# Time-mix stage of a two-layer model: the second mixed projection and the reciprocal change their places

## The diff under test

In TensorE's program the projection m = 1 of tile s comes directly behind m = 0, ahead of the out-projection of tile s - 2 and of the turned denominators of tile s - 1. In VectorE's program the reciprocal of tile s - 1 comes behind the moments of tile s + 2. No operation is added or taken away.

```diff
@@ VectorE, phase1
                 if live(s - 1):
                     decayed_sums(s - 1)
-                    reciprocals(s - 1)
                 if s < NT:
                     stats_ahead(s + 2)
+                if live(s - 1):
+                    reciprocals(s - 1)
                 if live(s - 2):
@@ TensorE, phase1
                     mixed(s, par, 0, (0, 1, 2))
+                    mixed(s, par, 1, (0, 1, 2))
                 if live(s - 2) and s <= NT:
                     first_out(s - 2, par)
                 if live(t):
                     turned_denominators(t)
-                if live(s):
-                    mixed(s, par, 1, (0, 1, 2))
                 if live(s):
                     norm, u = ahead_of(s + 1)
                     norm_turn(pe, norm, u, 1 - par, 0)
```

## What the kernel has to compute

```python
x_prev = jnp.pad(x, ((0, 0), (1, 0), (0, 0)))[:, :-1]
k = (x * mix_k + x_prev * (1.0 - mix_k)) @ Wk.T
v = (x * mix_v + x_prev * (1.0 - mix_v)) @ Wv.T
r = sigmoid((x * mix_r + x_prev * (1.0 - mix_r)) @ Wr.T)
# for every token, with decayed sums sa, sb over the earlier ones:
num = sa + exp(u + k) * v
den = sb + maximum(exp(u + k).sum(-1), 1e-6)
sa, sb = ew * sa + exp(k) * v, ew * sb + exp(k).sum(-1)
x = x + (r * num / den) @ Wo.T        # x is normalised (LayerNorm) before k, v and r
```

## The kernel as it stood

| | |
|---|---|
| time, median of 3 runs | 390.21 us (390.12 to 390.9) |
| the profiled execution | 389.63 us, span 387.7 us on its slowest core |
| busy in the span | PE 363.0 us (94%), DVE 295.3 us (76%), ACT 247.4 us (64%), POOL 182.1 us (47%) |
| time from 45 to 52 us | PE 7.00 us of 7.00, DVE 5.80, ACT 5.57, POOL 4.70 |
| time from 66 to 73 us | PE 5.47 us of 7.00, DVE 6.79, ACT 4.56, POOL 3.49 |
| granted TensorE clock, 17 to 80 us | 1.00 |

### Profiler output for the unedited kernel

How to read it: one execution, slowest core, us unless ns; L and a number is a source line. 1 busy time by engine, 2 the same in 40 slices (tenths; PEclk the granted TensorE clock), 3 DMA queues, 4 the chain that set the end, 5 groups by cost and what they waited for, 6 DMA issues and landing times.

```text
span 387.7 us, 8310 instructions; the slowest of 8 cores (385.4 to 387.7 us)
## 1 busy us (share of the span) xinstructions
PE 363.0 (94%) x3019; PEld 263.9 (68%) x3019; DVE 295.3 (76%) x828; ACT 247.4 (64%) x437; POOL 182.1 (47%) x230
## 2 busy tenths in 40 slices
PE   3799999799989989999999999999999989999995
PEld 2567777488878845656666566666666555988885
DVE  3678789989896367787778877788676887688884
ACT  3588878744333557867768677686777776444453
POOL 1285766523320928377676876766556301100006
PEclk9999999999999989999999999999999999999999
DMA  6992000000000000000000000000000000000000
GB/s 162 273 329 84 0 3 1 2 0 2 2 2 0 2 0 2 1 2 2 3 2 3 3 0 2 2 3 2 0 3 2 2 0 2 2 3 1 3 0 27
DMA packets 3751, 8.97 MB, mean 23 GB/s; under 512 B 352, under 2 KB 2272, under 8 KB 3456
## 3 DMA queue, kind: packets, MB, share of 16 engines
q1 hardware_dynamic: 3712, 8.45, 7.2%
HBM read 8.19 MB, written 0.26 MB: 22 GB/s over the span
## 4 chain that ended last, share of the span: by engine, by line
PE 65%; DVE 22%; issue 5%; POOL 2%; DMA 2%; ACT 2%; SPq 0%; POOLq 0%; DVEq 0%
PE ps L1489 12%; PE ps L1459 9%; PE ps L1554 9%; PE ps L1614 5%; PE ps L1599 5%; PE ps L1320 4%; DVE probs L1103 4%; PE ps L1321 4%; DVE probs L1110 4%; PE ps L1481 3%; DVE fh L1020 2%; PE ps L413 2%; DVE stats L342 2%; PE ps L1580 2%; DVE xn L380 2%
## 5 line engine op out<-in xcount | busy, mean ns | idle before, releaser
L1103 DVE SCALAR_TENSOR_TENSOR probs<-ps,cst 128x1024 f32<-128x1024 f32 x64 | 77.8, 1216 | 31.3 <-PE ps L1489 31.3
L579 POOL TENSOR_TENSOR dense<-dense,cst 128x512 f32<-128x512 f32 x48 | 61.1, 1275 | 61.8 <-ACT dense L856 61.6
L788 ACT ACTIVATE probs<-probs 128x1024 f32<-128x1024 f32 x64 | 67.7, 1058 | 22.1 <-DVE probs L1103 22.0
L1489 PE MATMUL ps<-dense 32*128 32x256 f32 (+1 forms) x512 | 64.1, 521 | 1.5 <-DVE probs L1103 1.1
L1554 PE MATMUL ps<-probs,vx 128*32 128x256 f32 (+1 forms) x1024 | 52.4, 331 | 1.9 <-ACT oT L870 0.9
L1489 PEld LDWEIGHTS ps<-dense 32*128 32x128 f32 x512 | 36.5, 185 | 24.2 <-PE ps L1489 11.1
L1459 PE MATMUL ps<-ax,wqkv 128*128 128x256 f32 x192 | 50.8, 390 | 0.7 <-ACT ax L754 0.7
L1554 PEld LDWEIGHTS ps<-probs,vx 128*32 128x32 f32 x1024 | 27.1, 109 | 27.4 <-issue 6.3
L796 ACT ACTIVATE he<-ps,vec 128x512 f32<-128x512 f32 x32 | 21.9, 689 | 28.5 <-PE ps L1599 28.5
L1110 DVE SCALAR_TENSOR_TENSOR probs<-ps,cst 128x1024 f32<-128x1024 f32 x32 | 38.8, 1213 | 0.1
L1459 PEld LDWEIGHTS ps<-ax,wqkv 128*128 128x128 f32 x192 | 33.5, 193 | 6.7 <-issue 3.0
(11 more groups left out here) (187 smaller groups left out, 721.3 us busy)
## 6 DMA issues: line engine op xcount, KB each, us to landing
w1s<-w_dram SPq DMA_DIRECT2D x1, 2048.0 KB, 12.6
w2s<-w_dram SPq DMA_DIRECT2D x1, 2048.0 KB, 18.4
fh<-ints_dram SPq DMA_DIRECT2D x1, 576.0 KB, 13.2
x<-x_in SPq DMA_DIRECT2D x2, 256.0 KB, 5.2
wts<-weights_in_dram SPq DMA_DIRECT2D x1, 452.0 KB, 6.3
cst<-consts_dram SPq DMA_DIRECT2D x1, 385.5 KB, 5.6
out_dram<-yout SPq DMA_DIRECT2D x1, 256.0 KB, 2.2
lat<-latent_dram SPq DMA_DIRECT2D x1, 144.0 KB, 3.6
```

Source lines behind the costliest of these rows:

```text
L579: pool.tensor_tensor(slots(r), slots(r), cst[:, at:at + T].unsqueeze(1).broadcast_to([P, HALVES, T]), ALU.mult).then_inc(a_qk, 1)
L788: act.activation(p, p, ACT.Exp, scale=SCALE).then_inc(a_pd, 1)
L1103: dve.scalar_tensor_tensor(first_keys(k, pair).rearrange("p (h c) t -> p h (c t)", c=2), ps[:, 2 + 2 * pair:4 + 2 * pair, :].rearrange("p ...
L1489: return pe.matmul(out.rearrange("p (i t) -> p i t", i=2), dense[rows, ring, KEY + j, keys], dense[rows, ring, qs:qs + 2, queries], start= ...
```

## A guess before measuring

TensorE bounds the steady tiles (7.19 us period), VectorE's chain the passage to the next stage. Steps 6 and 7 cost 0.8 to 2.6 us, likely 1.5; less 0.5 gives plus 1.0: 391.2 us, range 389.5 to 392.6.

## Timing with the edit

Run time stayed within half a per cent, up by 0.46%.

The kernel after took 391.96 us (median), the kernel before 390.31 us in the same comparison: a ratio of 1.0046, 95% interval 1.0032 to 1.0060, that is 1.2 to 2.3 us slower. The profiled execution took 392.0 us. The granted TensorE clock is 1.00 in every stretch of the time-mix stage, before and after, so what the stage lost is not a matter of the clock. Executions in which a die ran at a clearly lower granted clock, as one of 439.53 us after, are left out of every time and comparison here.

The account below looks back on a forecast made before the run.

Parts of the forecast that it names:

- The two steps whose moments end with the variance, s = 6 and 7: Reciprocal stands behind VectorE's variance: each step loses about 0.4 us if it slips in, 1.3 us if stuck; likely 1.5 together.
- nothing gives the delay back: After steps 6 and 7 the next stage's start hangs on VectorE's chain from the spreading, so their loss stays.
- The steady tiles: TensorE never stops, period 7.19 us; they gain about 0.1 us each, some 0.5 in all, and stand the later reciprocal.
- The saving of the joined matmuls: On TensorE, joining two blocks of mixed matmuls saves one change of kind, an estimated 0.2 us a tile.
- the shifts behind the reciprocal: ScalarE's copies behind the copy by channel, and GpSimd's low part, shift by about 0.8 us and use up their slack.
- the reason given: Transposes behind the denominators wait for ScalarE's normalisations, ending only about 0.2 us after they begin; so about 0.1 us allowed.
- The way to the other side: Variance slips through in both steps, joined matmuls save 1.4 us against 0.7 lost: 389.4 us; faster by over 0.2%: chance 0.12.

## Afterwards

### Why the prediction was right, and where it was not

**The measured outcome.** The kernel became slower by 1.65 us in the medians (391.96 against 390.31 us), where plus 1.0 us was forecast, 391.2 us within 389.5 to 392.6. The main cause is the reciprocal's new place behind the next tile's moments: with VectorE's exchange alone the kernel took 392.48 us, 0.60% more than before, and with TensorE's exchange alone 390.26 us, no difference. The time-mix stage is measured from spreading to spreading, TensorE's matmul that spreads a tile's reciprocals over the channels, which comes once in each of the steps 1 to 8. From the first to the eighth the stage took 52.07 us instead of 49.86, 2.21 us more, and the cores with a granted clock of 1.000 over the whole kernel took 2.15 us more (388.05 against 385.90 us). So the direction and the larger cause were right, and the size was not: the forecast of 1.0 us is less than half of what the stage lost.

**The two steps whose moments end with the variance, s = 6 and 7.** They were expected to cost 0.4 us each if the variance slips between GpSimd's two products and 1.3 us each if it gets stuck, about 1.5 us together. For step 6 that was right, in its size and in its way: the interval between spreadings grew by 1.30 us (7.21 to 8.51), the variance took 1.11 us and ended with GpSimd's product, and TensorE stood still for 1.18 us ahead of the spreading. With the reciprocal ahead of the variance but behind the moments in these two steps, this interval was 7.34 us, so 1.17 of the 1.30 us are the stuck variance and not the moments. This is the largest part of the loss. In step 7 the variance slipped in between the two products, just ahead of the second, and took 0.17 us, and the interval grew by 0.29 us (7.18 to 7.47), near the 0.4 forecast but not by its way. The spreading waited for its copy there only with its weight load, 0.18 us, and its matmuls not at all. The trace shows 0.27 us of it at the low part of the turned tile, which was late behind the late copy of step 6. With the reciprocal put back ahead of the moments in both steps, step 7 took 7.57 us, and with it ahead of the variance alone 7.46 us, so its place in step 7 does not decide how long that step is. That the two steps together came to 1.59 us, so close to 1.5, is in part luck.

That nothing gives the delay back was right: the last interval is 6.38 us in every kernel. At the passage to the next stage TensorE waits for VectorE in both kernels, 1.52 us before and 1.53 us after, as the prediction had it, and the 2.15 us of the cores at a granted clock of 1.000 are the 2.21 us of the stage within 0.1 us.

The Trainium skill, "SBUF — State Buffer", section "Who interferes with whom", says that VectorE and GpSimd share one pair of ports, that a `tensor_scalar` in a two-port mode or a VectorE instruction with two SBUF inputs contends for it, and that the side which comes later blocks until the other's whole instruction ends. The trace agrees. Four variances that met the product took 0.64, 0.99, 1.11 and 0.78 us, each ending within 0.05 us of the product, while the reciprocal, which reads PSUM, ran beside it in 0.53 us. The denominators' sum with two SBUF inputs took 1.07 us beside a cast instead of 0.42. Which mode the variance ran in, no run here shows.

**The steady tiles.** They were expected to give 0.1 us each, some 0.5 us in all, and to stand the later reciprocal "with almost nothing left". This step failed, and it is the main reason why the stage lost 2.2 us and not 1.0: the first five spreadings lie 0.62 us further apart than before, where 0.5 us less was forecast. Two errors are in it. The saving of the joined matmuls was mis-sized: with TensorE's exchange alone four tiles took 28.89 us instead of 29.09, 0.05 us a tile. And the shifts behind the reciprocal were counted as slack used up, not as waits. ScalarE copies the reciprocals before it copies the turned tile, so the low part that GpSimd makes of it came later. It had ended 0.8 us ahead of its matmul before; now GpSimd waited 0.74 us for its input in a tile, and TensorE waited for the low part in four tiles, three of them up to step 5. In step 2 the casts that GpSimd does behind the low part moved onto VectorE's denominators (0.75 to 1.07 us), and that interval grew by 0.32 us, a wait for the low part included. With the reciprocal put back in steps 6 and 7 alone this loss stayed, 29.71 us for the first part and a stage of 50.82 us against 49.86; with it put back in steps 1 to 5 alone it was gone, 28.94 us. So the reciprocal's place makes it. How it is shared between the low part and the casts is read from the trace and was not tested apart.

**TensorE's exchange.** That it would bring little was right, but not for the reason given, that the transposes behind the denominators wait for the normalised tile. With TensorE's exchange alone they start without a wait in the steps 3 to 6, though only 0.06 to 0.12 us behind the normalised tile. The joined matmuls saved 0.10 us and not the estimated 0.2, and 0.06 us of it went again in the transposes. The exchange also has a price that the prediction did not name: the denominators are turned later, the reciprocal, in its old place, waits up to 0.77 us for them in each tile, and step 7, where TensorE then waits 0.38 us for the normalised tile, took 7.58 instead of 7.18 us, which gives the saving back (stage 50.01 us against 49.86).

**The way to the other side** needed the variance to slip through in both steps and the full 0.2 us a tile; it slipped through in one, and the saving was a quarter of that. Its sum is off by a little: 1.4 us saved and 0.7 us lost from 390.21 us give 389.5 and not 389.4 us.

**What stays open.** With the reciprocal behind the variance in steps 6 and 7 alone the stage is 1.40 us longer and the cores at a granted clock of 1.000 are 1.30 us slower, but the time of the slowest core grew by 1.6 to 2.7 us. Whether the change has a part in what the cores below 1.00 add is not shown.

### What to carry to other kernels

An instruction that is moved behind others in an in-order program waits for all of them, also for one that is tiny but held by another engine: look up how long each of them took in every step, not in the steady one alone. Follow the moved result through all its readers and through what stands behind those readers in their own programs; here the reciprocal's slack was nearly enough for its own reader in the steady tiles, and the low part of the turned tile, two engines further on, came late. Before counting a gain from denser matmuls, look at which operand the next one waits for.

### What the runs showed of the hardware

A VectorE instruction over 128 x 4 elements took up to 1.11 us when a GpSimd product over 128 x 512 was under way, and ended with it; it took 0.17 us when it came 0.08 us ahead of one. The trace shows the held time as busy and not as a wait. The hold seems to go the other way too: the GpSimd cast of 128 x 384 elements, 0.51 us before, took 1.85 us (from 29.39 us) when the end of VectorE's denominators and its scan over 128 x 514 (29.72 us, 1.21 us long) ran beside it. Joining two blocks of mixed matmuls made the second one 1.41 instead of 1.51 us long, from its first start to the next instruction's start, but the transposes behind the denominators then took 0.42 instead of 0.36 us, so most of the saving was gone at once.
